# Graph messages and a mixture of experts: smaller first edge load, source rows normalised in 7 + 3, two memsets per product batch, expert 4 requested earlier

**Profiler page.** One profiled execution on the slowest core, in us unless ns is written; L12 is line 12 of the kernel. 1 busy time (PEld: TensorE's weight loads), 2 busy tenths in 40 slices (PEclk: granted clock), 3 DMA queues, 4 the chain that ended last, 5 costly groups with the idle time before them and its releaser, 6 DMA issues.

```text
span 1044.8 us, 25069 instructions
## 1 busy us (share of the span) xinstructions
PE 863.1 (83%) x9543; PEld 523.8 (50%) x9544; DVE 559.4 (54%) x1132; ACT 219.0 (21%) x564; POOL 360.7 (35%) x388
## 2 busy tenths in 40 slices
PE   0266767767676766899999999999999989999978
PEld 0155555545555544674644544545445436454455
DVE  5899999999999998783121111121111111112116
ACT  1232322222232311421121112121111121112100
POOL 5456373726345500024223233232322322322120
PEclk9999999999998999999999999999998999999989
DMA  9966575857576654769999999999999999999736
GB/s 287 341 217 216 190 252 211 274 167 268 184 266 203 204 203 164 260 266 351 384 391 395 394 388 395 393 391 393 388 394 402 389 392 400 391 387 391 324 111 266
DMA packets 69228, 320.73 MB, mean 307 GB/s; under 512 B 12864, under 2 KB 13017, under 8 KB 48204
## 3 DMA queue, kind: packets, MB, share of 16 engines
q1 hardware_dynamic: 47215, 261.20, 65.1%
q0 software_dynamic: 21248, 56.55, 16.7%
q10 hardware_dynamic: 605, 0.72, 0.2%
HBM read 308.55 MB, written 12.93 MB: 308 GB/s over the span
## 4 chain that ended last, share of the span: by engine, by line
PE 53%; DVE 19%; issue 11%; DVEq 10%; DMA 4%; POOL 1%; ACT 0%; SPq 0%; PEld 0%; PEldq 0%; ACTq 0%; POOLq 0%
PE ps L1346 21%; DVE big L650 15%; PE ps L1405 11%; PE ps L950 7%; DVEq L641 6%; PE ps L1280 3%; DVEq L648 3%; PE ps L977 3%; DMA big<-in_L_ffn_Wu 3%; PE ps L1378 2%; PE ps L1339 2%; PE ps L1399 1%; DVEq L650 1%; PE ps L669 1%; POOL big L526 1%
## 5 line engine op out<-in xcount | busy, mean ns | idle before, releaser
L650 DVE TENSOR_TENSOR big<-big 128x640 f32 (+1 forms) x512 | 371.4, 800 | 3.6 <-issue 2.2
L669 PE MATMUL ps<-big,mixed 128*32 128x128 f32 x5024 | 175.0, 285 | 134.1 <-DVE big L650 134.0
L1346 PE MATMUL ps<-big 128*64 128x512 f32 x1024 | 238.4, 608 | 11.7 <-issue 7.9
L669 PEld LDWEIGHTS ps<-big,mixed 128*32 128x32 f32 x5024 | 138.9, 113 | 185.9 <-DVE big L650 161.2
L367 POOL DMA_INDIRECT big<-xn_d,big x147 | 171.9, 1170 | 156.3 <-PE ps L669 114.0
L1235 POOL DMA_INDIRECT big<-h_d,big x64 | 63.1, 985 | 360.0 <-issue 268.0
L1356 DVE TENSOR_TENSOR mixed<-big,ps 128x256 f32<-128x256 f32 x64 | 27.0, 421 | 264.3 <-ACT big L1353 264.0
L1346 PEld LDWEIGHTS ps<-big 128*64 128x64 f32 x1024 | 68.9, 138 | 137.4 <-issue 134.0
L1405 PE MATMUL ps<-big,mixed 128*64 128x256 f32 x1024 | 124.6, 385 | 0.2 <-issue 0.2
L1306 POOL DMA_INDIRECT y_d<-big x74 | 75.4, 1019 | 123.2 <-DVE big L1418 95.4
L1405 PEld LDWEIGHTS ps<-big,mixed 128*64 128x64 f32 x1024 | 67.9, 136 | 34.6 <-issue 3.3
(11 more groups left out here) (226 smaller groups left out, 655.1 us busy)
## 6 DMA issues: line engine op xcount, KB each, us to landing
big<-in_L_ffn_Wg SPq DMA_DIRECT2D x64, 1024.0 KB, 18.4
big<-in_L_ffn_Wu SPq DMA_DIRECT2D x64, 1024.0 KB, 23.4
big<-in_L_ffn_Wd SPq DMA_DIRECT2D x64, 1024.0 KB, 20.8
big<-in_edge_attr SPq DMA_DIRECT2D x31, 1280.0 KB, 7.6
big<-y_d SPq DMA_DIRECT2D x10, 768.0 KB, 10.7
big<-xn_d,big POOLq DMA_INDIRECT x147
big<-in_L_ffn_sWg SPq DMA_DIRECT2D x2, 1024.0 KB, 8.4
big<-in_L_ffn_sWu SPq DMA_DIRECT2D x2, 1024.0 KB, 11.3
```

The lines of the kernel that those rows point to most:

```text
L650: ins = dve.tensor_tensor(pr[k % 2][:, 0:chunks, EXT * p:EXT * (p + 1)], xs[s][:, 0:chunks, ds(o1, EXT)], es[s][:, 0:chunks, ds(o2, EXT)], ...
L669: ins = pe.matmul(edge_bank(k // SPQ)[WIN * h:WIN * (h + 1), h0:h0 + HP * EXT], onehot[s][:, CW * h + r, :], pr[k % 2][:, CW * h + r, :], ...
L1346: ins = pe.matmul(bank(k2)[TA * h:TA * (h + 1), :].rearrange("p (w f) -> p w f", w=2), xgT[k2][:, k, 0:TA], gu[:, :, k, W * h:W * (h + 1)] ...
```

**Starting point.**

| | before |
|---|---|
| time, median of 3 | 1047.44 us (1045.97 to 1048.48) |
| time of the profiled execution | 1045.97 us |
| its span | 1044.8 us |
| PE busy | 863.1 us (83%) |
| DVE busy | 559.4 us (54%) |
| ACT busy | 219.0 us (21%) |
| POOL busy | 360.7 us (35%) |
| DMA, mean | 307 GB/s |

**Task.**

```python
def gnn(x_nodes, x_edges, path_coeffs, src, dst, path_indices):
    x1 = x_nodes[src].reshape(-1, 16, 32)          # 16 segments of 32
    x2 = x_edges.reshape(-1, 16, 32)
    i1, i2, i3 = path_indices.T                    # 64 paths
    contrib = path_coeffs[None, :, None] * x1[:, i1, :] * x2[:, i2, :]
    edge_out = zeros.at[:, i3, :].add(contrib)
    return zeros.at[dst].add(edge_out.reshape(-1, 512))

def ffn(x, Wr, sWg, sWu, sWd, Wg, Wu, Wd):
    shared = sum(swiglu(x, sWg[e], sWu[e], sWd[e]) for e in range(2))
    gate = normalised_top_6(softmax(x @ Wr))       # 64 experts
    routed = sum(swiglu(x, Wg[e], Wu[e], Wd[e]) * gate[:, e:e + 1] for e in range(64))
    return shared + routed + x

x = x + gnn(layernorm(x), edge_attr_512, path_coeffs, src, dst, path_indices)
x = x + ffn(layernorm(x), Wr, sWg, sWu, sWd, Wg, Wu, Wd)
```

**Modification.** Four things are done. (1) Only one quarter of the first group's edge rows is requested at the start, the other three after the store of xn. (2) The ten raw chunks signal on two semaphores, seven and three, and are normalised in two calls, each with its own statistics and its own inverse standard deviation; ScalarE scales all but the last chunk, VectorE that one. (3) For the first eleven of a group's 16 steps a one-element memset stands on VectorE after the second and after the fourth product, where there was one after the fourth. (4) Expert 4's weights are requested right behind those of expert 3, without a wait for the gathers of the first four experts' rows.

```diff
@@ -375,7 +375,7 @@
         return load(sync, name, *rows(lambda r: (X[r, b0:b1, :], x.rearrange("(b p) d -> p b d", p=BP)[r, b0:b1])))
 
     x_first, x_last = load_x("ld_x_a", 0, BA_), load_x("ld_x_b", BA_, NB)
-    load_edges(0, 0, quarters=range(2))
+    load_edges(0, 0, quarters=range(1))
     g_src = G(pool.memset(src_r[0:QW, :], 0))
     G(pool.memset(ident[:, :], 0.0))
     G(pool.memset(ones[:, :], 1.0))
@@ -519,13 +519,13 @@
                           bank(0)[:, 0:NR * CW].rearrange("p (r g) -> p g r", r=CW)))
         after(pool, V)
 
-    x_raw = sem("x_raw")
-    RAW_ACT = RAW // 2
+    x_raw = [sem(f"x_raw{k}") for k in (0, 1)]
+    RAW_A = RAW - 3
     ln1 = layer_norm(lambda b: xn[:, b, :], x_there, by_act=range(BA_, NB))
     for c in range(RAW):
         pool.indirect_dma_start(xs[0][:, c, :], None, x[:, :],
                                 bass.IndirectOffsetOnAxis(ap=idx[:, c:c + 1], axis=0)
-                                ).then_inc(x_raw, 16)
+                                ).then_inc(x_raw[c >= RAW_A], 16)
     sync.wait_ge(V.sem, ln1[BA_ - 1])
     s_xa, n_xa = store_rows(sync, "st_xn_a", 0, BA_)
     act.wait_ge(A.sem, ln1[NB - 1])
@@ -533,7 +533,7 @@
     sync.wait_ge(G.sem, g_rest)
     sync.wait_ge(s_xa, n_xa)
     sync.wait_ge(s_xb, n_xb)
-    load_edges(0, 0, quarters=range(2, QW), short=True)
+    load_edges(0, 0, quarters=range(1, QW), short=True)
     after(dve, G, g_const)
     after(pe, G, g_const)
     dve.wait_ge(s_dst, n_dst)
@@ -651,7 +651,7 @@
                                         xs[s][:, 0:chunks, ds(o1, EXT)], es[s][:, 0:chunks, ds(o2, EXT)], ALU.mult)
                 if p == HP - 1:
                     ins.then_inc(part_ok, 1)
-                if k <= EC // PER and p == HP - 1:
+                if k <= EC // PER and p % 2 == 1:
                     dve.memset(opening[:, HP // 2 * k + p // 2:HP // 2 * k + p // 2 + 1], 0.0)
 
     def contract(t, s, k, chunks=EC):
@@ -732,23 +732,29 @@
     sync.wait_ge(x_in[0], 16 * (EC0 - RAW))
     sync.wait_ge(s_zero, n_zero)
     load_edges(1, SHORT)
-    dve.wait_ge(x_raw, 16 * RAW)
-    for c in range(RAW):
-        V(dve.bn_stats(raw6[:, c, :], xs[0][:, c, :]))
-    V.own()
-    for c in range(RAW):
-        V(dve.bn_aggr(rawmv[:, c, :], raw6[:, c, :]))
-    V.own()
-    inverse_std(rawmv[:, :, 1], rawst[:, 0, :], rawst[:, 1, :], rawst[:, 2, :], rawst[:, 3, :])
-    V(dve.scalar_tensor_tensor(rawst[:, 4, :], rawmv[:, :, 0], -1.0, rawst[:, 2, :], ALU.mult, ALU.mult))
-    after(act, V)
-    for c in range(RAW_ACT):
-        A(act.activation(xs[0][:, c, :], xs[0][:, c, :], ACT.Identity, scale=rawst[:, 2, c:c + 1],
-                         bias=rawst[:, 4, c:c + 1]))
-    for c in range(RAW_ACT, RAW):
-        V(dve.tensor_scalar(xs[0][:, c, :], xs[0][:, c, :], rawmv[:, c, 0:1], rawst[:, 2, c:c + 1],
-                            ALU.subtract, ALU.mult))
-    V.own()
+    def normalise_raw(c0, c1):
+
+        dve.wait_ge(x_raw[c0 > 0], 16 * (c1 - c0))
+        for c in range(c0, c1):
+            V(dve.bn_stats(raw6[:, c, :], xs[0][:, c, :]))
+        V.own()
+        for c in range(c0, c1):
+            V(dve.bn_aggr(rawmv[:, c, :], raw6[:, c, :]))
+        V.own()
+        r1, shift = rawst[:, 2, c0:c1], rawst[:, 4, c0:c1]
+        inverse_std(rawmv[:, c0:c1, 1], rawst[:, 0, c0:c1], rawst[:, 1, c0:c1], r1, rawst[:, 3, c0:c1])
+        V(dve.scalar_tensor_tensor(shift, rawmv[:, c0:c1, 0], -1.0, r1, ALU.mult, ALU.mult))
+        after(act, V)
+        for c in range(c0, c1):
+            if c == RAW - 1:
+                VV(dve.tensor_scalar(xs[0][:, c, :], xs[0][:, c, :], rawmv[:, c, 0:1], rawst[:, 2, c:c + 1],
+                                     ALU.subtract, ALU.mult))
+                continue
+            A(act.activation(xs[0][:, c, :], xs[0][:, c, :], ACT.Identity, scale=rawst[:, 2, c:c + 1],
+                             bias=rawst[:, 4, c:c + 1]))
+
+    normalise_raw(0, RAW_A)
+    normalise_raw(RAW_A, RAW)
     after(dve, A)
     rows_stored(dve)
     after(dve, V, v_sel)
@@ -906,6 +912,7 @@
     after(sync, V, ln2[NB - 1])
     s_h, n_h = load(sync, "st_h", *rows(lambda r: (h_d.rearrange("(b p) d -> p b d", p=BP)[r], H[r])))
     load_expert(3, 3)
+    load_expert(4, 4)
 
     BC, BEU, BT, BEG, BH, BY = 2, 3, 4, 5, 6, 7
     s_pair = sem("st_pairs")
@@ -1256,8 +1263,6 @@
     for s in range(1, 4):
         gather(s, s, s)
 
-    sync.wait_ge(g_in[3], 16)
-    load_expert(4, 4)
     for t in range(NS, E):
         sync.wait_ge(gu_ok, t - NS + 3)
         load_gate_up(t, t % NS)
```

**Estimate beforehand.** Two stages in series: VectorE's products to about 415 us, then from 450 us TensorE busy nearly throughout with the DMA at full share. -1 + 0.7 - 5.5 + 1, about -5 us, gave 1042.8 us, range 1037.5 to 1048.5.

**After the run.** Change in run time: +0.81%.

The changed kernel takes 1055.34 us (median of 7, 1051.6 to 1058.46), before 1047.44 us. The ratio is 1.0081 with a 95% interval of 1.0063 to 1.0099: slower, where the prediction had about 5 us faster. The profiled execution has a span of 1056.8 us where the one before had 1044.8. Those two lie 12 us apart, more than the 7.9 us of the medians, so the traces are used for where time went and the ratios for how much.

The account below looks back on a forecast made before the run.

Parts of the forecast that it names:

- Expert 4's weights: Start of the expert stage: 3 MB requested early fill idle DMA time, 5.5 us of lead that TensorE can use.
- The contention term: Start of the expert stage: the first items' gathers now share the DMA with weights, +1 us.
- The lead: Expert stage: 8 us of weights fill idle DMA, slot releases take 2.5 back, 5.5 us stay for TensorE.
- The opening: Before the first product: the 7 and 3 split and less edge traffic ahead of the sources, -1 us together.
- The sum: Before the products: last row at 42.6 us against 41.05, less 2 to 3 us for lighter edge traffic, -1 us.
- The memsets: VectorE's products: 88 more memsets, 5 us at most if fully exposed, taken as almost hidden, +0.7 us.
- The prediction's premise: Message stage, to about 415 us: VectorE's products follow one another without waits.
- The strongest slower case: Whole kernel: late first gathers shift engines 5 us, memsets cost 5, lead unused, opening gives back part; about 1053 us; slower 0.11.

**Why the prediction was wrong.**

The prediction had 1042.8 us, about 5 us faster; the change made the kernel slower. The main cause: expert 4's 3 MB of weights were requested ahead of the gather of the first item's rows, which then landed late; TensorE stood for them and worked on at the lower clock. With this part alone the kernel took 1053.42 us against 1047.98, a ratio of 1.0046 (1.0028 to 1.0064), which is over half of the 1.0081 of the whole change.

**Expert 4's weights, forecast -5.5 us of lead and +1 us of contention: both wrong.** First the contention. The gather of the first item's rows went into a DMA that was at full share. It took 6.7 us to land in the changed kernel and 7.20 with this part alone, where it took 3.6 before. The transposes of those rows were next in TensorE's program, and it stood for 2.57 us; from 454 to 456 us it did nothing at all, and its granted clock fell to 0.50, the lower level, where it stayed to 464 us. The first sixteen gate and up products then took 6.58 us instead of 3.65. In all the distance to the kernel before grew by 6.8 us within one item. The contention term had counted a late landing as 1 us and had no clock in it, though the trace of the kernel before has such a case: TensorE stood 3.17 us before the gate and up products at 785.54 us, the granted clock was 0.50 from 786 to 790 us, and these products took 6.50 us. The Trainium skill says in "TensorE: Matmul & The Clock Gate", section "HAM oscillation — how this bites in real kernels", that a wait for a DMA can send TensorE back to the slow clock, so that the work after the wait starts cold; the trace agrees (0.69, then 0.50). It was the wait and not the full DMA: with expert 4 requested behind the first gather the DMA share was also 1.00 from 450 to 460 us, TensorE did not stand, and the clock stayed at 1.00.

That the gather was slowed and not queued behind everything also shows. With this part alone DMA work kept up a share of 0.87 and more until 456 us, and the gather, issued at 446.52 us, had landed at 453.7. The Trainium skill's "DMA: Bandwidth & Descriptors", section "Queues, rings and completion order", has each DMA engine alternate between the queues that have work, packet by packet; a landing at twice the time of before fits that, but no run here separates it from other ways of sharing.

The lead was worth nothing, and this was the step that carried the sum. I counted idle DMA time as time that weights could gain: 8 us, of which slot releases were to take 2.5. They took all of it. SyncE's next requests wait for slots that TensorE frees. In the kernel before the DMA had finished all that was asked of it by 478 us, and the next down weights could be requested only at 478.5; anything earlier was already caught up there. With expert 4 requested 6.95 us earlier and no stall, those requests came at 467.13 and 478.77 us instead of 466.77 and 478.50, and the time did not move: ratio 0.9999 (0.9979 to 1.002). From the second item on the profiled executions of all eight kernels needed 584.7 to 585.3 us. TensorE's later waits before its gate and up products (7.9 us before, 7.6 us changed) are thus not shortened by an earlier first request. That they are weights running late, as I read them, may well be so: from 480 to 980 us the DMA share was 1.01 or 1.02 in every stretch of 20 us of the kernel before. What would shorten them was not tried.

**The opening, forecast -1 us: wrong in sign.** The first product came 1.77 us later. The sum put ScalarE's last row at 42.6 us by its new order and took off 2 to 3 us for lighter traffic ahead of the sources. The order alone was better than that: with only the split in 7 and 3 ScalarE started at 33.59 us, where the sum had 34.4, and ended at 41.55. (The items that the sum names for the earlier start add up to 2.75 us, which gives 34.7.) The traffic gave back nothing that can be told. VectorE's first conversion of the sources began at 9.27, 9.37 and 9.42 us in the three of the eight profiled kernels that have the edge quarters moved, and between 8.96 and 9.90 us in the five others. And I did not ask what the moved quarter, 1.28 MB, would meet in its new place. There it shares the DMA with the gathers of the first group's last source rows, and the last of these took 10.04 us to land, where it took 6.1 us at most before. With the edge quarters moved alone the first product waited 3.21 us for those rows and came at 43.25 us instead of 42.03; the kernel took 1049.4 us against 1047.66, a ratio of 1.002 (1.0003 to 1.0038). The split alone moved the first product by 0.49 us, with a ratio of 1.0009 (0.9991 to 1.0027); neither is clear of the noise, as openings that were not changed differ by 1.06 us (first product at 41.62 to 42.68 us).

**The memsets, forecast +0.7 us: near, by the trace.** There they cost about 1 us: 0.12 us for each of eight groups, 47.30 against 47.18. The ratio of that part alone is 0.9988 (0.9974 to 1.0002), so in the time it can't be told.

**What stays open.** In the changed kernel the message stage, first product to first add, was 3.0 us longer than before (382.1 against 379.1). The memsets explain 1 us. VectorE also waited for TensorE four times, 2.3 us in all, instead of twice for 1.2, in stretches of 10 us with a granted clock of 0.73 to 0.94; around the two waits of before it was 0.80 and 0.83. With the change less expert 4 this stage took 381.0 us. Such waits come and go without a change of the stage: there were none in the two kernels in which only expert 4's request was moved, and four with the split alone. So they may be chance; it is not shown. (The prediction's premise that the products follow one another without waits was off by the 1.2 us.) The loss through expert 4 is 6.8 us by the pair of traces, and by the timed runs of that part alone about 4.8 us (0.0046 x 1048), or 5.4 by the medians. The profiled execution of that kernel was the slowest of its six; whether that explains the difference is not settled.

**The strongest slower case** named the right event, the gathers of the first items landing late and shifting every engine; slower at all was given a chance of 0.11. The 1053 us of that case lies near the measured 1055.34, in part by luck: it took 5 us for the shift (6.8 by the traces), 5 us for the memsets (about 1), and a gain in the opening where there was a loss. It had no clock in it either. SyncE's wait for the gathered rows, 16.8 us, which the prediction set out to remove, was what kept the weights away from the first gather.

**What to carry to other kernels.**

Before a bulk load is moved earlier, list the small transfers that will be in flight with it and who waits for each: here one late gather, with TensorE standing behind it, cost 6.8 us by the traces, and the 7.9 us of idle DMA that were filled returned nothing. Idle DMA time is a gain only if what follows can also come earlier; with a ring of slots look for the next moment when the queue runs empty and waits for a release, since here the lead ended there. And a short stall of TensorE is to be priced with the clock after it: here 2.6 us of waiting came with 4.1 us more of slower work.

**What the runs showed that I had not expected.**

- A one-element memset between two products of VectorE is recorded with 0.06 us and adds about 0.01 us (0.12 us for eleven of them).
- A gather of 128 rows of 2 KB, the last of the first group, took 10.04 us to land in the changed kernel, 9.98 with the edge quarters alone and 10.85 with all but expert 4, and 5.0 to 6.7 us at most in the five kernels with two quarters requested at the start; the gather of the first item's rows took 3.6 us in a quiet moment and 6.7 to 7.2 behind 3 MB of weights.
- From the second item on, the expert stage took 584.7 to 585.3 us in the profiled executions of eight kernels, though the work in front of it differed by up to 11.6 us.
